# Attention joined to the block of first FFN and projections, with the rotations moved ahead of the weights' low parts

## The diff under test

Attention's queues are appended to the first block's, so that no barrier stands between projections and attention; semaphores stand for what each side needs of the other. The weights' low parts 4 to 7 and their high parts move into the loop over the items. The last item's turn and low part move behind the first scores and their rows. For the last two items GpSimd places the second copy of the high part. The PSUM banks of the projection are dealt out anew. The last three hunks shown are VectorE's and TensorE's order at the start of attention.

```diff
+    SHARED = (len(ITEMS) - 2, len(ITEMS) - 1)
...
-    PT, PQ, PR = (4, 5), (6, 7, 0), (1, 2, 3)
+    PT, PQ, PR = (0, 1), (4, 5, 2), (6, 7, 3)
+    FIRST_GROUPS = NT + len(OWN_TILES)
...
-    def gpsimd(pool):
+    def wt1_read(eng):
+        eng.wait_ge(s_mm, FIRST_GROUPS)
+
+    def xt_read(eng):
+        eng.wait_ge(s_mm, len(ITEMS))
+
+    def turns_read(eng, i):
+        eng.wait_ge(s_qlo, i + 1)
+
+    def first_placed(eng):
+        eng.wait_ge(s_rows, 16 * (NKV + 1))
+        eng.wait_ge(s_ones, 2)
+        eng.wait_ge(s_v, NT)
+        eng.wait_ge(s_placed_hi, 2 * QUAD * FIRST_GROUPS)
+        eng.wait_ge(s_placed_lo, QUAD * FIRST_GROUPS)
+
+    def all_placed(eng):
+        eng.wait_ge(s_placed_hi, 2 * QUAD * FIRST_GROUPS + QUAD * len(SHARED))
+        eng.wait_ge(s_placed_lo, QUAD * len(ITEMS))
+        eng.wait_ge(s_placed_upper, QUAD * len(SHARED))
...
+
+        def place_upper(i):
+            pool.wait_ge(s_qhi, i + 1)
+            pool.wait_ge(s_qr, len(ITEMS))
+            for quad in range(QUAD):
+
+                after(pool, s_placed_upper, QUAD * SHARED.index(i) + quad)
+                pool.tensor_copy(place(i, quad, 2), tiles(qs[:, i % 2, 0, 0:width(i)], quad)).then_inc(s_placed_upper, 1)
         for ones in (slice(0, HD), slice(2 * HD, 3 * HD)):
             pool.memset(va[:, :, :, ones], 1.0).then_inc(s_ones, 1)
-        for c in range(PER, 2 * PER):
-            w_lo(c)
         for i in range(len(ITEMS)):
             if i in LAST_PIECES:
                 for c in LAST_PIECES[i]:
                     w_lo(c)
             rotated(i)
-
-            pool.dma_start(ka[96:128, i, :], d["keyrows"]).then_inc(s_rows, 16)
-
-        pool.wait_ge(s_stored, 16 * 2 * NT)
-        pool.wait_ge(s_xn, NT)
-        pool.dma_start(qa[96:97, :, :, :].rearrange("p g h n -> p (g h n)"), d["flagrow"]).then_inc(s_rows, 16)
-        pool.wait_ge(s_rows, 16 * (NKV + 1))
-
-    def scalar(act):
+            if i < PER:
+                w_lo(PER + i)
+            if i < PER:
+                for kv in (2 * i, 2 * i + 1):
+                    pool.dma_start(ka[96:128, kv, :], d["keyrows"]).then_inc(s_rows, 16)
+            if i == NT:
+
+                pool.wait_ge(s_stored, 16 * 2 * NT)
+                pool.wait_ge(s_xn, NT)
+                pool.dma_start(qa[96:97, :, :, :].rearrange("p g h n -> p (g h n)"), d["flagrow"]).then_inc(s_rows, 16)
+            if i == SHARED[0]:
+                clear_added(pool)
+        for i in SHARED:
+            place_upper(i)
+        pool.wait_ge(s_placed_upper, QUAD * len(SHARED))
+
...
             for quad in range(QUAD):
-                for row in ((0, 1) if ITEMS[i][1] == KV else (0, 2)):
+                for row in ((0,) if i in SHARED else (0, 1) if ITEMS[i][1] == KV else (0, 2)):
...
         for i in range(len(ITEMS)):
             if ITEMS[i][1] == KV:
                 v_out(i)
+            if i < PER:
+                w_hi(PER + i)
             if i + 1 in LAST_PIECES:
                 for c in LAST_PIECES[i + 1]:
                     w_hi(c)
             if i == NT:
                 act.wait_ge(s_stored, 16 * 2 * NT)
+            if i == SHARED[0]:
+                act.wait_ge(s_const, 80)
+                cast_constants(act)
             q_hi(i)
...
                 dve.wait_ge(s_stored, 16 * 2 * NT)
             if i:
-                q_lo(i - 1)
-        q_lo(len(ITEMS) - 1)
+                q_lo(dve, i - 1)
...
+    def last_turn(pe):
+        q_turn(pe, len(ITEMS) - 1)
...
-            qkv.gpsimd(pool)
+            qkv.gpsimd(pool, heads.clear_added)
+            heads.gpsimd(pool)
...
-            qkv.scalar(act)
+            qkv.scalar(act, heads.cast_constants)
+            heads.scalar(act)
...
             qkv.tensor(pe)
+            heads.tensor(pe)
...
+        qkv.xt_read(sp)
...
+    def clear_added(pool):
+        qkv.wt1_read(pool)
+        pool.memset(added[:, :, :, :], 0.0).then_inc(s_init, 1)
...
+    def cast_constants(act):
+        qkv.wt1_read(act)
+        act.activation(identb[:], identf, ACT.Copy).then_inc(s_cast, 1)
+        act.activation(laterb[:], later, ACT.Copy).then_inc(s_cast, 1)
+        act.activation(edge[:], edgef, ACT.Copy).then_inc(s_cast, 1)
...
+        rows(0, 1)
+        qkv.last_low(dve)
+        rows(0, 0)
+        rows(1, 1)
...
+    def tensor(pe):
+        pe.wait_ge(s_cast, 3)
+        pe.wait_ge(s_init, 1)
+        qkv.first_placed(pe)
+        qkv.turns_read(pe, N - 3)
+
+        def scores(G, t):
+            keys = (FIRST + t + 1) * P
+            if G == N // 2 and t == 1:
+                qkv.all_placed(pe)
...
+        scores(0, 1)
+        qkv.last_turn(pe)
+        scores(0, 0)
+        turn(0, 1)
+        scores(1, 1)
+        turn(0, 0)
+        qkv.turns_read(pe, N - 1)
```

More of the change, by code:

```diff
@@ L337, in x_lo, with q_lo, last_low @@
                               xt[:, t, 0, ks, :].bitcast(F32), ALU.subtract).then_inc(s_lo, 1)
+    def q_lo(dve, i):
+        dve.wait_ge(s_qhi, i + 1)
+        after(dve, s_placed_lo, QUAD * (i - 1))
+        lo = qs[:, i % 2, 1, 0:width(i)]
+        dve.tensor_tensor(lo, ps[:, PR[i % RING], 0:width(i)], qs[:, i % 2, 0, 0:width(i)].bitcast(F32), ALU.subtract).then_inc(s_qlo, 1)
+        dve.wait_ge(s_qlo, i + 1)
+        for quad in range(QUAD):
+            dve.tensor_copy(place(i, quad, 2 if ITEMS[i][1] == KV else 1), tiles(lo, quad)).then_inc(s_placed_lo, 1)
+    def last_low(dve):
+        q_lo(dve, len(ITEMS) - 1)
     def vector(dve):
@@ L355, in rotate @@
                 .then_inc(s_rd, 1)
[L357 to L365, removed]
         dve.wait_ge(s_rope, 16)
@@ L372, in vector, with q_turn @@
             if i:
-                q_lo(i - 1)
-        q_lo(len(ITEMS) - 1)
+                q_lo(dve, i - 1)
+    def q_turn(pe, i):
+        pe.wait_ge(s_qr, i + 1)
+        after(pe, s_qlo, i - RING + 1)
+        for j in range(width(i) // P):
+            ins = pe.transpose(ps[:, PR[i % RING], j * P:(j + 1) * P], straight[:, i % 2, j * P:(j + 1) * P], ident[:])
+        ins.then_inc(s_qt, 1)
+    def last_turn(pe):
+        q_turn(pe, len(ITEMS) - 1)
     def tensor(pe):
@@ L399, in products @@
             ins.then_inc(s_mm, 1)
[L401 to L407, removed]
         for t in range(2):
@@ L416, in tensor, with ffn_first @@
             if i:
[L417 to L422, removed]
+                q_turn(pe, i - 1)
+    return Projection(load_first, load_rest, gpsimd, scalar, moments, first_low, spread, invert, norm, x_lo, vector, tensor,
+                      wt1_read, xt_read, last_low, last_turn, turns_read, first_placed, all_placed)
+def ffn_first(nc, tag, x_dram, y_dram, d, w_dram, tiles, attention):
     tokens = SEQ
@@ L888, in _ @@
             qkv.vector(dve)
+            heads.vector(dve)
         @block.tensor
@@ new lines, in attend @@
+    m_ = Space(nc, ctx, "at")
+    qa, ka, va, consts = tiles.qa, tiles.ka, tiles.va, tiles.consts
+    identf, later, edgef = consts["ident"], consts["later"], consts["edge"]
+    older = consts["older"].rearrange("p (a c) -> p a c", a=4)
+    flag = consts["flag"].rearrange("p (u h) -> p u h", u=OT)
+    identb, laterb, edge, cm, m8, left, own, ownsum, added, edgepen, prob, raw, o, ot, wnat, wt, x, psc, pa, pst, po = at_tiles
+    s_cast, s_init, s_flag = m_.sem("cast"), m_.sem("init"), m_.sem("flagged")
@@ new lines, in attend @@
+    s_seq = m_.sem("vector_seq")
+    s_sc, s_cm = m_.sem("scores"), m_.sem("chunk_max")
+    s_pa, s_qa = m_.sem("added_turned"), m_.sem("added_placed")
+    s_st, s_p, s_dg = m_.sem("scores_t"), m_.sem("prob"), m_.sem("diagonal")
+    s_raw = m_.sem("values_copied")
+    s_pv, s_inv, s_o = m_.sem("values"), m_.sem("inverse_sums"), m_.sem("divided")
+    s_oh, s_ol = m_.sem("o_hi"), m_.sem("o_lo")
+    s_own, s_edge = m_.sem("own_chunks"), m_.sem("edge_penalty")
+    s_w = [m_.sem(f"w{i}") for i in range(WB)]
@@ new lines, in attend, with head, values, nth @@
+    s_whi, s_wlo = m_.sem("w_hi"), m_.sem("w_lo")
+    s_x, s_mm, s_y = m_.sem("x"), m_.sem("products"), m_.sem("y")
+    f2 = second_ffn(nc, ctx, f2_tiles, identf, x, d, w_dram, out)
+    LINKS = 3
+    PER = OT * LINKS
+    EXPS = QT * GROUP // 2
+    def head(h):
+        return slice(h * HD, (h + 1) * HD)
+    def values(G):
+        return psc[:, GROUP - 1, :] if G == N - 1 else po
+    def nth(G, t):
+        return OT * G + OT - 1 - t
+    def sync(sp):
+        qkv.xt_read(sp)
+        for k in range(N):
+            after(sp, s_wlo, k - WB + 1)
+            sp.dma_start(wnat[:, k % WB, :], d["w_o"][k * P:(k + 1) * P, :]).then_inc(s_w[k % WB], 16)
+            if k == 0:
+                sp.dma_start(x[:], x_dram.rearrange("(t p) d -> p t d", p=P)).then_inc(s_x, 16)
+        sp.wait_ge(s_st, EXPS * N)
+        sp.wait_ge(s_pv, N - 1)
+        f2.load_first(sp)
+        sp.wait_ge(s_mm, HALVES * OT)
+        f2.load_rest(sp)
@@ new lines, in cast_constants, with scalar, place, exp @@
+    def cast_constants(act):
```

(211 more changed lines are left out.)

394 lines of the change are left out of this document (76 added, 318 removed).

## The computation

```
x = x + 0.5 * ffn(layernorm(x))        # NF4 weights + LoRA, relu, hidden 2752
x = x + attention(layernorm(x))
x = x + 0.5 * ffn(layernorm(x))

attention: q = rope(x wq.T), k = rope(x wk.T), v = x wv.T   # 32 heads of 32, 8 key heads
  scores = q k.T / sqrt(32), causal
  chunk_max = max of scores over chunks of 16 keys; the 8 best chunks of each query are kept
  allowed = causal & (kept chunk | first 128 keys | last 128 keys)
  out = softmax(where(allowed, scores, NEG)) v  @ wo.T
```

## Baseline

| what | value |
|---|---|
| time, median of 3 runs (lowest to highest) | 671.97 us (671.3 to 672.61) |
| the profiled execution: its own time, and its span | 671.29 us, 669.6 us |
| spans of the 8 cores | 662.6 to 669.6 us |
| busy: PE, DVE, ACT, POOL | 89%, 74%, 64%, 14% |
| TensorE's granted clock, mean of the slowest core | 0.943 |

### One profiled run, no edit

The page is one execution under the profiler, slowest core; times in us unless marked ns, Lnnn a source line. Parts: engine busy times, 40 slices in busy tenths (PEclk is TensorE's granted clock), DMA queues, the critical chain, the costliest instruction groups (busy, mean ns, idle before and its releaser), DMA issues. The chain is left out here.

```text
span 669.6 us, 8655 instructions; the slowest of 8 cores (662.6 to 669.6 us)
## 1 busy us (share of the span) xinstructions
PE 597.7 (89%) x3312; PEld 472.2 (71%) x3312; DVE 495.9 (74%) x837; ACT 427.0 (64%) x445; POOL 92.0 (14%) x93
## 2 busy tenths in 40 slices
PE   0497999999999999996569649999999799999997
PEld 0375778777878888884457527656568699997886
DVE  5989999999987999767226958688737656555542
ACT  5679998999969999821248854556653244444330
POOL 0000000000000000001345514355650000000000
PEclk9997999999999999996879955899999799999999
DMA  8953454454577654545041030001234445445541
GB/s 251 320 209 126 158 188 158 160 217 157 197 221 260 216 191 158 199 161 165 21 115 56 14 125 33 33 33 32 65 87 143 158 133 171 170 159 180 183 140 63
DMA packets 31017, 97.51 MB, mean 146 GB/s; under 512 B 4176, under 2 KB 5328, under 8 KB 30624
## 3 DMA queue, kind: packets, MB, share of 16 engines
q1 hardware_dynamic: 30560, 96.40, 42.1%
q0 software_dynamic: 416, 0.56, 0.4%
HBM read 70.73 MB, written 26.21 MB: 145 GB/s over the span
## 5 line engine op out<-in xcount | busy, mean ns | idle before, releaser
L636 ACT ACTIVATE f_wf<-f_wf 128x2048 f32<-128x2048 f32 (+1 forms) x144 | 244.3, 1763 | 13.2 <-DVE f_wf L757 12.2
L916 PE MATMUL f_ps<-f_xt,f_hilo 128*128 128x512 f32 x528 | 126.4, 396 | 4.2 <-DVE f_hilo L780 4.2
L947 PE MATMUL f_ps<-f_hilo,f_ht 128*128 128x512 f32 x528 | 121.7, 390 | 0.0
L916 PEld LDWEIGHTS f_ps<-f_xt,f_hilo 128*128 128x128 f32 x528 | 100.9, 191 | 28.3 <-DVE f_hilo L780 4.6
L947 PEld LDWEIGHTS f_ps<-f_hilo,f_ht 128*128 128x128 f32 x528 | 99.3, 188 | 21.2
L1109 DVE TENSOR_TENSOR f_hilo<-f_wf,f_hilo 128x1024 fp32r<-128x1024 f32 x44 | 53.9, 1225 | 41.2 <-ACT f_hilo L1198 41.2
L1198 ACT ACTIVATE f_hilo<-f_wf 128x1024 fp32r<-128x1024 f32 x44 | 46.4, 1055 | 32.4 <-PE f_ps L1274 31.7
L1249 PE MATMUL f_ps<-f_xt,f_hilo 128*128 128x256 f32 x528 | 66.8, 282 | 0.0
L1249 PEld LDWEIGHTS f_ps<-f_xt,f_hilo 128*128 128x128 f32 x528 | 64.9, 189 | 0.2
L1274 PE MATMUL f_ps<-f_hilo,f_ht 128*128 128x512 f32 x264 | 62.4, 396 | 0.0
L1274 PEld LDWEIGHTS f_ps<-f_hilo,f_ht 128*128 128x128 f32 x264 | 49.3, 188 | 11.7
(11 more groups left out here) (169 smaller groups left out, 818.1 us busy)
## 6 DMA issues: line engine op xcount, KB each, us to landing
f_wf<-codes SPq DMA_DIRECT2D x44, 512.0 KB, 4.9
weights<-f_wf SPq DMA_DIRECT2D x44, 512.0 KB, 2.6
f_wf<-weights SPq DMA_DIRECT2D x44, 512.0 KB, 3.7
qkv_wnat<-w_qkv SPq DMA_DIRECT2D x12, 512.0 KB, 5.1
at_wnat<-w_o SPq DMA_DIRECT2D x8, 512.0 KB, 3.7
f_under_h<-x SPq DMA_DIRECT2D x4, 512.0 KB, 9.2
f_under_x<-x SPq DMA_DIRECT2D x1, 2048.0 KB, 12.8
x<-f_under_x SPq DMA_DIRECT2D x8, 256.0 KB, 3.5
```

The costliest lines, as they stand in the source:

```text
L636: act.activation(chunk(i), chunk(i), ACT.Prelu, scale=scale, bias=bias, alpha=alpha).then_inc(s_chain, 1)
L916: pe.matmul(out, w[wi][:, k, :], xt[:, xi, k, :], start=(k == 0 and wi == 0 and xi == 0), stop=False)
L947: ins = pe.matmul(out, ht[:, hi, j, t * P:(t + 1) * P], w[wi][:, jj, :], start=(j == 0 and hi == 0 and wi == 0), stop=False)
```

## Expected

The prediction took TensorE to be starved twice, ahead of the first turned keys and at the joint. About 9 us net from the projections plus 6 from the joint: 672 less 15 to 16, or 656.5 us; range 646 to 663.

## Measured

New time over old: 0.9767, so faster.

| | before | after |
|---|---|---|
| time, median of 4 runs (lowest to highest) | 672.25 us (671.3 to 672.61) | 656.24 us (655.93 to 657.3) |
| profiled execution: its own time, its span | 671.29 us, 669.6 us | 657.3 us, 655.6 us |
| spans of the 8 cores | 662.6 to 669.6 us | 648.0 to 655.6 us |
| granted clock of the slowest core | 0.943 | 0.945 |

The ratio is 0.9767, 95% interval 0.975 to 0.9784: 16.0 us less.

What follows compares the result with a forecast made beforehand.

Steps and rivals of the forecast that it cites:

- The projections, net 9 us: Projections: first rotation ahead of the low parts cuts TensorE's idling, less a new wait for weights; about 9 us net.
- The idle part: Projections, ahead of the first keys' turn: it runs near 331 instead of 340.40, some 9.5 us less idle.
- escape the cold clock: Projections: products behind the first keys' turn no longer run at a lowered clock, an estimated 1 to 2 us more gained.
- The wait for the last weights: Projections: the first group of queries would wait 2 to 3 us for its last weights, as low parts come between rotations.
- The joint, net 6 us: Between projections and attention: without the barrier scores start about 12 us earlier, VectorE takes half back; about 6 us net.
- The scores, counted from the last projection product: Joint: first scores may start 1 to 2 us after the last products, about 12 us earlier.
- VectorE took half of that back: Joint: VectorE owes two subtractions with four copies each, 3 us a time, around the first chunk maxima, costing half.
- The clock: Joint: with early scores coming thinly between waits for VectorE, TensorE's clock was expected to fall again.
- until the value products begin: Joint: the clock stays at 0.50 until the value products, near 421 us in the timeline before.
- The 8 us named for a clock that holds: Joint: were the clock to hold at full speed, some 8 us more would go; chance one in four.
- GpSimd's interleaved queue: Way to slower: GpSimd's mixed queue starves two product groups and first edge penalties by over 15 us, near 675 us; slower 0.04.

## Review

### Why the prediction was right, and where it missed

The forecast was 656.5 us, 9 us from the projections and 6 from the joint; 656.24 us was measured. Total and direction held, but on the slowest cores of the two profiled executions, whose spans are 14.0 us apart, the two terms measured 5.7 and 8.0 us: they missed by 3.3 and 2 us, in opposite directions. By the medians of the eight cores it was 6.4 and 9.3 us. That the total came within 0.3 us is therefore luck: two misses cancelled.

- **Main cause.** TensorE stood idle twice, for reasons of order and not of work: once because GpSimd made four low parts of weights ahead of the addition that TensorE's next turn needed, and once because the barrier held the first scores until ScalarE's last copies were done, 12.2 us behind the last products. The wait for the first turned keys fell from 12.46 to 3.11 us, the one between projections and scores from 10.10 to 0.79 us. In a later set of runs, on one chip, the kernel before took 670.6 us (the median of its undisturbed runs), with the order alone changed 663.4, with the join alone 663.7, and 657.1 with both but for the order of the first scores: 7.2 and 6.9 us, 14.1 in sum, against 13.5 together, from three or four runs each that spread over up to 3.3 us. Each half pays by itself.
- **The projections, net 9 us.** The idle part came as said (9.35 us less). What failed first is the clause that the products behind it "escape the cold clock": on the slowest core they took 8.38 us against 7.55 before. Four of the eight cores kept the full clock across 3.1 us of idleness (5.70 us for the 24 products) and four lost it (6.85 to 8.38). The slowest core is among the latter, so its clock costs where a gain of 1 to 2 us was entered: all products of the projections together took 51.7 us against 50.1. The wait for the last weights, entered with 2 to 3 us, was 3.87, where 0.6 us had been before. Two shorter waits for turned items, 1.5 us together, went as well; the forecast had no term for them. That gives 9.35 - 3.9 + 0.6 - 1.6 + 1.5, or 6 us. Measured from the last turn of x to the last projection product, the stage got 5.7 us shorter on the slowest core and about 7 at most on the others.
- **The joint, net 6 us.** The scores, counted from the last projection product, came 12.3 us earlier, as said, and VectorE took half of that back, as said: the second tile's maxima stood 11.9 us behind the first scores instead of 6.15, and the first transposed scores came 20.9 instead of 27.3 us behind the last projection product, 6.4 us earlier. VectorE's four copies ahead of the first maxima took 2.88 us beside GpSimd's own (2.39 before), and the second tile's scores waited 3.64 us and the third 2.96 us for maxima. What the sum had not entered lies behind the transposed scores: TensorE was busy throughout on the slowest core and needed 12.2 us to the first value product instead of 13.8. So the joint gave 8.0 us on the slowest core; the term was mis-sized by 2 us there, and by 3 on the median core.
- **The clock.** It fell, as expected. That it stays low "until the value products begin" was wrong: with the change it returned for good 25 us behind the start of the last projection product on seven cores, 6 us ahead of the first value product at 31, and 31 us behind it on the slowest, where the values came at 33.1; the time at 0.50 fell from 37.5 to 23.9 us there. This is where the joint's surplus over 6 us comes from. From the first transposed scores to the first value product, the traces of the two kernels and of six variants show 10.1 to 10.4 us on 23 of the 24 cores where the clock returned 4 to 5 us into the stretch (11.0 on one), 12.0 to 12.4 where it returned at 10 to 11, and 13.8 or 13.9 where it stayed at 0.50 to the end. The 8 us named for a clock that holds were not to be had in the way tried: with 22 additional products in the waits it held 10 us longer, and the first value product came at the same 31.0 us, because VectorE's chain bounds the joint up to the transposed scores, at 20.8 us with these products and 20.9 without.
- **GpSimd's interleaved queue**, named as the way to a slower kernel, cost TensorE the one wait of 3.9 us and no more.
- **The named refinements.** The lead of the first scores over the last turn, undone, gave 657.1 us, 0.9 more and within the noise. GpSimd's share of the last copies, given back to ScalarE, cost about 3 us on undisturbed cores (a median span of 653.6 against 650.6 us, both with additional products in TensorE's waits): not by load on ScalarE, since all before the transposed scores came 1.3 us earlier, but in the clock, which returned 31 to 39 us behind the last projection product instead of 25, and with it in the stretch behind the transposed scores. Why it returned later, no run settles.

VectorE's copies slow beside GpSimd's: four took 1.95 us alone, 2.85 us beside GpSimd's own four. The Trainium skill, page "SBUF — State Buffer", section "Who interferes with whom", says that VectorE's copies in the modes that use both ports and GpSimd's instructions exclude each other, the later one waiting for the whole instruction. The trace agrees in direction, 0.9 us over four copies.

### What to carry to other kernels

When an engine idles for an item that another engine has not reached in its queue, look at what that queue holds ahead of it: here four independent low parts stood before one addition of 0.72 us, and the swap was worth about 7 us. Give each phase's critical first item the head of the helper's queue, and expect part of it back where the postponed work was needed (3.9 of 9.35 us). A barrier between two phases costs the tail of the slowest helper, not that of the busy engine: here ScalarE's last copies ended 12.2 us behind TensorE's last products, and semaphores on the few things really needed gave about 7 us. While one engine's chain bounds a joint, neither an earlier start of the next engine nor a faster clock for it paid (0.9 us, within the noise, and nothing). Behind the chain, where TensorE was busy throughout, its clock made the same work 10.2 or 13.8 us long.

### What the runs showed of the hardware

- The same wait of 3.11 us left the granted clock at 1.00 (2.4 GHz) on four cores and took it to 0.50 (1.2 GHz) on four; 24 products of 512 columns behind it took 5.70 or 6.85 to 8.38 us. In the 3.87 us wait it fell also on the four cores that had kept it through the first: the six products behind it took 2.90 us there, and 1.62 us at full clock in the kernel before. The Trainium skill, page "TensorE: Matmul & The Clock Gate", section "What's actually happening", says that the default state is throttled and that activity releases it; the trace agrees in that the clock fell after idleness and stood at 0.50 or 1.00 there. That TensorE was busy did not always release it, as the next point shows; there the measurement decides.
- Work alone did not bring the clock back soon. Before the change TensorE was busy for 4.00 of 4.00 us in each stretch from 405 to 421 us and stayed at 0.50; behind the first turn, with products of 512 columns back to back, it was back within about 6 us of work (24 such products, 5.70 us at full clock, took 7.55). In the joint it returned 25 us in on seven cores of the changed kernel and at 32 to 39 with only GpSimd's share of the copies given back to ScalarE, though TensorE's work was the same.
- The cores of one program differ by such falls with the same work: the changed kernel's slowest core had a mean clock of 0.945 and 655.6 us, five others 0.965 and 649.4 to 651.9 us. The mean clock alone does not rank them: a core at 0.955 was the fastest, at 648.0 us.
